# Two-layer graph network on 8 cores: where the engines jump, the order of the own part, the late list's tiles and the layout of the input buffers

## What was changed

All engines jump to their main body first, and what stood ahead of the jump (SyncE's loads, the constants, the first part of ScalarE) stands inside it; ScalarE loads its function table by hand. The load of w1_all goes from ScalarE's queue to SyncE's, behind xt. The matmul for the bound goes ahead of the one that needs w1_all. Three PSUM banks instead of four hold projections; the lists' results lie in bank 5. In the own part the first reach sums go ahead of the high parts on ScalarE and ahead of the low parts on VectorE, and TensorE's projections are spread between the own groups. The late list keeps the early list's comparisons and makes the other 20 tiles only; `valid` and `beyond` are made behind them. xt lies ahead of the own buffers in the arena, and the first gather into the arena no longer waits for the last own group and the mask.

```diff
--- before.py
+++ after.py
@@ -53,7 +53,7 @@
 WIDE = 3e38
 F_LIMIT = 30.0
 ACT_REACH = 3
-XW_BANK, XW_BANKS = 2, 4
+XW_BANK, XW_BANKS = 2, 3
 OWN_BANKS = (6, 7, 0, 1)
 OWN_ORDER = [*range(1, NQ), 0]
 CHAIN_AT = ((1, 3), (5, 7))
@@ -104,8 +104,8 @@
 
         arena = sb("arena", [P, max((REC_SLOTS - EARLY) * REC, IN_SLOTS * NB * OWN + N)], I32)
         early_rec = sb("early_rec", [P, EARLY * REC], I32)
-        own_in = arena[:, 0:IN_SLOTS * NB * OWN].rearrange("p (s b i) -> p s b i", s=IN_SLOTS, b=NB)
-        xt_sb = arena[:, IN_SLOTS * NB * OWN:IN_SLOTS * NB * OWN + N].bitcast(F32)
+        xt_sb = arena[:, 0:N].bitcast(F32)
+        own_in = arena[:, N:N + IN_SLOTS * NB * OWN].rearrange("p (s b i) -> p s b i", s=IN_SLOTS, b=NB)
 
         def rec_in(k):
 
@@ -219,8 +219,8 @@
         y_t_ps = ps[:, 6, 0:F]
         wh_ps = ps[:, 7, 0:F + 3]
         wa_ps = ps[:, 1, 0:2]
-        slot_ps = ps[:, 2, 0:NK]
-        count_ps = ps[:, 2, NK:NK + 1]
+        slot_ps = ps[:, 5, 0:NK]
+        count_ps = ps[:, 5, NK:NK + 1]
         f1_rows_ps = ps[:, 7, 0:OWN]
         f_far_ps = ps[0:1, 6, 0:P]
 
@@ -228,7 +228,7 @@
             return ps[:, t // ATT, t % ATT * HW + first:t % ATT * HW + last]
 
         bound_ps = ps[:, 0, 0:F]
-        index_ps = ps[:, 3, 0:NK]
+        index_ps = ps[:, 5, 2 * NK:3 * NK]
 
         w_landed, w1_landed, small_landed = sem("w_landed"), sem("w1_landed"), sem("small_landed")
         xt_landed = [sem(f"xt_landed{i}") for i in range(NQ // 2)]
@@ -248,7 +248,7 @@
             sem("parts_ready"))
         at_step, at_ready, index_made, index_ready, chunks_ready = (
             sem("at_step"), sem("at_ready"), sem("index_made"), sem("index_ready"), sem("chunks_ready"))
-        early_counted = sem("early_counted")
+        early_counted, beyond_ready = sem("early_counted"), sem("beyond_ready")
         own_summed = sem("own_summed")
         xb_own_ready, xb_ready = sem("xb_own_ready"), sem("xb_ready")
         binned, turned, copied_first, copied_last, aggregated = (
@@ -345,19 +345,21 @@
 
         @block.sync
         def _(sp):
-            sp.dma_start(w0t_sb[:], w0t).then_inc(w_landed, 16)
-            for i in range(NQ // 2):
-                sp.dma_start(xt_sb[:, i * 2 * GROUP:(i + 1) * 2 * GROUP], xt[i]).then_inc(
-                    xt_landed[i], 16)
-            for i, q in enumerate(OWN_ORDER):
-                if i >= IN_SLOTS:
-                    sp.wait_ge(own01_ready, i - IN_SLOTS + 1)
-                    sp.wait_ge(reach_ready, (i - IN_SLOTS + 1) * ACT_REACH)
-                    sp.wait_ge(reach_end_ready, i - IN_SLOTS + 1)
-                sp.dma_start(own_in[:, i % IN_SLOTS].rearrange("p b i -> p (b i)"), own_t[q]).then_inc(
-                    own_landed[i % IN_SLOTS], 16)
-
             sp.br("usual_SP")
+
+            def load():
+                sp.dma_start(w0t_sb[:], w0t).then_inc(w_landed, 16)
+                for i in range(NQ // 2):
+                    sp.dma_start(xt_sb[:, i * 2 * GROUP:(i + 1) * 2 * GROUP], xt[i]).then_inc(
+                        xt_landed[i], 16)
+                sp.dma_start(w1_all_sb[:, 0:2 * F + 2], w1_all).then_inc(w1_landed, 16)
+                for i, q in enumerate(OWN_ORDER):
+                    if i >= IN_SLOTS:
+                        sp.wait_ge(own01_ready, i - IN_SLOTS + 1)
+                        sp.wait_ge(reach_ready, (i - IN_SLOTS + 1) * ACT_REACH)
+                        sp.wait_ge(reach_end_ready, i - IN_SLOTS + 1)
+                    sp.dma_start(own_in[:, i % IN_SLOTS].rearrange("p b i -> p (b i)"), own_t[q]).then_inc(
+                        own_landed[i % IN_SLOTS], 16)
 
             def write_out(done):
 
@@ -369,6 +371,7 @@
                 sp.wait_ge(out_landed, 64)
                 sp.br("done_SP")
             with nc.body("usual_SP", valid_engines=[mybir.EngineType.SP]):
+                load()
                 write_out(0)
                 sp.wait_ge(wide_known, 1)
                 wide = sp.value_load(is_wide[0:1, 0:1], min_val=0, max_val=1)
@@ -378,24 +381,25 @@
 
         @block.gpsimd
...
+            def constants():
...
@@ -412,8 +416,6 @@
                 pool.indirect_dma_start(rec_in(k)[:, REC_FIRST:REC], None, rec_rest[:, :], where, **bound).then_inc(
                     rest_landed[s], 16)
 
-            pool.wait_ge(norm_consts, 2)
-
             def chain(c):
 
                 pool.wait_ge(vare_ready, c + 1)
@@ -424,6 +426,8 @@
 
 
             def first_gathers():
+                constants()
+                pool.wait_ge(norm_consts, 2)
                 pool.wait_ge(early_counted, 1)
                 pool.wait_ge(index_ready, 1)
                 n_early = pool.value_load(early_chunks[0:1, 0:1], min_val=0, max_val=EARLY_GROUPS * NB)
@@ -436,10 +440,12 @@
                     with pool.If(n_early < k + 1):
                         gather(k)
 
+                pool.wait_ge(own01_ready, NQ - 2)
+                pool.wait_ge(xw_made, NQ)
+                gather(EARLY)
                 pool.wait_ge(own01_ready, NQ)
-                pool.wait_ge(xw_made, NQ)
                 pool.wait_ge(mask_ready, OT)
-                for k in range(EARLY, REC_SLOTS):
+                for k in range(EARLY + 1, REC_SLOTS):
                     gather(k)
 
             def round_of(r, count, n):
@@ -472,13 +478,14 @@
 
         @block.scalar
         def _(act):
-            act.wait_ge(w_landed, 16)
-            nc.scalar.activation(w0_abs, w0t_sb[:], ACT.Abs).then_inc(x_top_ready, 1)
-            act.wait_ge(xt_landed[0], 16)
-            act.dma_start(w1_all_sb[:, 0:2 * F + 2], w1_all).then_inc(w1_landed, 16)
-            act.wait_ge(xt_landed[NQ // 2 - 1], 16)
-            act.dma_start(b_rows[:], b0.to_broadcast([P, F])).then_inc(small_landed, 16)
-            act.dma_start(x_own_sb[:], x_own).then_inc(small_landed, 16)
+            nc.scalar.preload_act_table(ACT.Exp)
+
+            def first_part():
+                act.wait_ge(w_landed, 16)
+                nc.scalar.activation(w0_abs, w0t_sb[:], ACT.Abs).then_inc(x_top_ready, 1)
+                act.wait_ge(xt_landed[NQ // 2 - 1], 16)
+                act.dma_start(b_rows[:], b0.to_broadcast([P, F])).then_inc(small_landed, 16)
+                act.dma_start(x_own_sb[:], x_own).then_inc(small_landed, 16)
 
             def high_part(q):
                 t = slice(q * NB, (q + 1) * NB)
@@ -498,14 +505,14 @@
                                          accum_out=reach[:, (q - 1) * NB + b:(q - 1) * NB + b + 1]).then_inc(reach_ready, 1)
 
             def own_part():
+                first_part()
+                find_reached(0)
                 act.wait_ge(ones_ready, 1)
                 act.wait_ge(scale_ready, 1)
-                for q in range(XW_BANKS):
-                    high_part(q)
-                for i in range(NQ - 1):
+                for i in range(1, NQ - 1):
+                    for q in ((2 * i - 2, 2 * i - 1) if i < 3 else (i + 1,)):
+                        high_part(q)
                     find_reached(i)
-                    if i + XW_BANKS < NQ:
-                        high_part(i + XW_BANKS)
 
             def chain_project(c):
 
@@ -643,35 +650,41 @@
 
             def list_nodes(late, tiles, chunks):
 
+                pe.wait_ge(slot_step, 3 * late + 2)
+                pe.wait_ge(at_step, 2 * late + 2)
+                known = late * EARLY_GROUPS * NB
                 for t in range(tiles):
-                    if t % LIST_TILES == 0:
-                        pe.wait_ge(at_ready, late * LISTS_EARLY + t // LIST_TILES + 1)
+                    if t >= known and (t - known) % LIST_TILES == 0:
+                        pe.wait_ge(at_ready, late * LISTS_EARLY + (t - known) // LIST_TILES + 1)
                     mm = nc.tensor.matmul(index_ps[:, 0:chunks], at_row[:, :, t], node_at[:, 0:chunks, t],
                                           start=(t == 0), stop=(t == tiles - 1))
                 mm.then_inc(index_made, 1)
 
-            pe.wait_ge(w_landed, 16)
             def own_part():
+                pe.wait_ge(w_landed, 16)
                 for q in range(XW_BANKS):
                     project_group(q)
+                pe.wait_ge(x_top_ready, 2)
+                nc.tensor.matmul(bound_ps, x_top_rows, w0_abs, start=True, stop=True).then_inc(bound_made, 1)
                 pe.wait_ge(w1_landed, 16)
                 nc.tensor.matmul(wa_ps, w1t_sb, a_sb, start=True, stop=True).then_inc(wa_made, 1)
-                pe.wait_ge(x_top_ready, 2)
-                nc.tensor.matmul(bound_ps, x_top_rows, w0_abs, start=True, stop=True).then_inc(bound_made, 1)
                 pe.wait_ge(consts, 2)
                 pe.wait_ge(ones_ready, 1)
                 pe.wait_ge(w1_ready, 1)
-                for q in range(XW_BANKS, NQ):
+                for q in (3, 4):
                     project_group(q)
-                for i in range(NQ - 1):
-                    if i == NQ - 2:
-                        number_slots(1, NK)
+                own_group(0)
```

(85 more changed lines are left out.)

## The program it belongs to

```python
def _L0_gnn_ref(x, adj, W, b):
    a = (adj == 1).astype(x.dtype)
    deg = jnp.sum(a, axis=1, keepdims=True)
    agg = jnp.einsum('ij,jf->if', a, x) / deg
    return agg @ W.T + b

def _L1_gnn_ref(h, adj, W, a):
    Wh = h @ W
    a1, a2 = (a[:F_OUT, 0], a[F_OUT:, 0])
    f1 = Wh @ a1
    f2 = Wh @ a2
    e = jax.nn.leaky_relu(f1[:, None] + f2[None, :], negative_slope=0.2)
    e = jnp.where(adj > 0, e, -9e15)
    return jax.nn.elu(jax.nn.softmax(e, axis=1) @ Wh)

x = _layernorm(x + _L0_gnn_ref(x, adj, L0_gnn_W, L0_gnn_b))
x = _layernorm(x + _L1_gnn_ref(x, adj, L1_gnn_W, L1_gnn_a))
```

## Baseline

| | before |
|---|---|
| time, median of 3 (lowest to highest) | 157.53 us (156.95 to 158.74) |
| profiled execution: span of the slowest core, beside the timed runs (no time of its own is given) | 157.8 us (cores 150.8 to 157.8), against 156.95, 157.53 and 158.74 us |
| PE / DVE / ACT / POOL busy | 74% / 75% / 41% / 40% |
| DMA moved, mean rate | 38.85 MB, 246 GB/s |
| bytes of the gathers (software queue) | 27.32 MB |
| chain that ended last: issue, DMA, DVE, POOL | 23%, 22%, 18%, 18% |

### One profiled run, no edit

How to read it: one execution, slowest core, us unless ns; L and a number is a source line. 1 busy time by engine, 2 the same in 40 slices (tenths; PEclk the granted TensorE clock), 3 DMA queues, 4 the chain that set the end, 5 groups by cost and what they waited for, 6 DMA issues and landing times.

```text
span 157.8 us, 2735 instructions; the slowest of 8 cores (150.8 to 157.8 us)
## 1 busy us (share of the span) xinstructions
PE 116.6 (74%) x903; PEld 102.3 (65%) x903; DVE 117.9 (75%) x302; ACT 65.3 (41%) x187; POOL 63.1 (40%) x68
## 2 busy tenths in 40 slices
PE   0019509976999289689479599999999989995800
PEld 0019409964788267478368479899998969994800
DVE  5166148599999898999595497898897689827592
ACT  4000053999700030364624715647274353556211
POOL 4000000200481087898838167969605134311012
PEclk9999985899599759999968959999999999998675
DMA  3899889999249999999999999999999840000002
GB/s 52 282 292 319 230 221 364 343 297 311 108 153 315 291 332 350 325 356 308 341 342 335 338 330 340 339 335 321 344 351 319 328 160 0 4 0 0 0 0 69
DMA packets 6070, 38.85 MB, mean 246 GB/s; under 512 B 860, under 2 KB 1500, under 8 KB 2140
## 3 DMA queue, kind: packets, MB, share of 16 engines
q0 software_dynamic: 3456, 27.32, 51.5%
q1 hardware_dynamic: 2016, 10.68, 21.5%
q10 hardware_dynamic: 576, 0.59, 1.6%
HBM read 40.11 MB, written 0.26 MB: 256 GB/s over the span
## 4 chain that ended last, share of the span: by engine, by line
issue 23%; DMA 22%; DVE 18%; POOL 18%; PE 10%; ACT 5%; SPq 1%; ACTq 1%; POOLq 1%; DVEq 0%
DMA early_rec<-rec_rest,index 16%; DMA arena<-xt 6%; POOL arena L410 5%; POOL arena L412 4%; DVE own L865 4%; PE ps L737 4%; PE ps L719 3%; DVE weights L919 3%; POOL xb L450 2%; POOL early_rec L410 2%; DVE reach L872 2%; ACT xparts L486 2%; POOL rstd L422 2%; DVE xparts L858 1%; POOL early_rec L412 1%
## 5 line engine op out<-in xcount | busy, mean ns | idle before, releaser
L719 PE MATMUL ps<-xparts,a01t 128*128 128x257 f16 x384 | 51.6, 285 | 2.8 <-ACT a01t L534 2.7
L719 PEld LDWEIGHTS ps<-xparts,a01t 128*128 128x128 fp8e5 x384 | 39.0, 102 | 9.7 <-issue 2.2
L422 POOL TENSOR_TENSOR rstd<-vare,minus_half 128x1 f32<-128x1 f32 x16 | 23.1, 1492 | 31.0 <-DVE vare L985 31.0
L534 ACT ACTIVATE a01t<-ps 128x512 f32<-128x512 f32 x24 | 13.7, 597 | 29.2 <-PE ps L705 28.8
L619 PE MATMUL ps<-w0t_sb,arena 128*128 128x128 f32 x64 | 12.4, 382 | 15.6 <-issue 11.2
L619 PEld LDWEIGHTS ps<-w0t_sb,arena 128*128 128x128 f32 x64 | 12.0, 294 | 15.8 <-issue 15.8
L705 PE MATMUL ps<-ident,a 128*128 128x128 f32 x96 | 14.8, 288 | 7.9 <-DVE a L1003 5.3
L630 PE MATMUL ps<-xparts,own 128*128 128x257 f16 x128 | 16.7, 292 | 2.2 <-DVE own L865 2.2
L705 PEld LDWEIGHTS ps<-ident,a 128*128 128x128 f32 x96 | 11.4, 147 | 9.5 <-DVE a L1003 6.6
L630 PEld LDWEIGHTS ps<-xparts,own 128*128 128x128 fp8e5 x128 | 13.0, 104 | 5.1 <-DVE own L865 2.6
L497 ACT ACTIVATE a<-arena 128x512 int8<-128x512 int32 x21 | 13.0, 619 | 2.9 <-issue 2.7
(11 more groups left out here) (132 smaller groups left out, 204.1 us busy)
## 6 DMA issues: line engine op xcount, KB each, us to landing
arena<-own_t SPq DMA_DIRECT2D x8, 1024.0 KB, 14.7
arena<-xt SPq DMA_DIRECT2D x4, 512.0 KB, 8.0
x_own_sb<-x_own ACTq DMA_DIRECT2D x1, 256.0 KB, 14.7
w_all_sb<-w_all ACTq DMA_DIRECT2D x1, 129.0 KB, 11.2
out<-arena SPq DMA_DIRECT2D x1, 128.0 KB, 1.8
out<-arena ACTq DMA_DIRECT2D x1, 128.0 KB, 2.0
arena<-rec_first,index POOLq DMA_INDIRECT x6, 22.6
arena<-rec_rest,index POOLq DMA_INDIRECT x6, 23.7
```

What stands on the lines that cost most here:

```text
L422: nc.gpsimd.tensor_tensor(rstd[:, c % OT:c % OT + 1], vare[:, c % OT:c % OT + 1], minus_half[:, 0:1], ALU.pow).then_inc(rstd_ready, 1)
L534: nc.scalar.activation(a01t[:, k % 2, half * N // 8:(half + 1) * N // 8].bitcast(F32), ps[:, 2 + half, :], ACT.Copy).then_inc(copied, 1)
L719: mm = nc.tensor.matmul(ps[:, 4 + k % 2, 0:XW], a01t_tiles[:, k % 2, q, :, b], xparts[:, q * NB + b, :], start=(q == 0 and b == 0), stop=( ...
```

## Timing with the edit

Change in run time: -2.9%.

The changed kernel takes 153.36 us (median of 6 runs, 153.05 to 154.15), against 157.89 us before (median of 6, 156.95 to 158.74). The ratio is 0.971, with a 95% interval of 0.968 to 0.975: 4.5 us faster.

What follows compares the result with a forecast made beforehand. Before 55 us the late jump, then gathers waiting for the early list, were taken as limits; from 60 us, full DMA. Sum: 157.5 - 4.9 (hole) - 0.6 (start) = 152.0 us, 8 in 10 between 148.8 and 155.6 us.

Steps and rivals of the forecast that it cites:

- a stream of DMA with one hole: Whole run: DMA engines full from 60 us, idle around 40 to 48 us; filling that gap ends the run earlier.
- The term for the hole: Windows of 40 to 48 us: idle DMA time filled by earlier gathers, 0.89 x 4 + 0.33 x 4 = 4.9 us.
- The term for a better filled start: Start of the run: DMA slightly better filled, perhaps another 0.6 us, an estimate.
- I expect no new hole: Late list: needed only after two early records, some 14 us of DMA, and one of four comparison steps shorter.
- start on the own groups 4 to 5 us earlier: Own part: ScalarE and VectorE begin some 4 to 5 us earlier; this head start is not counted in the sum.
- The early index did stand before the sixth own group landed: Own part: early index expected before the sixth own tile has landed; no separate size.
- the gathers followed the own loads without a gap: After the own loads: gathers expected to follow with no idle DMA between; no separate size.
- three things at once: Own part: jumps before first waits, scale free of second weights, sums and early list before most scaling bring the earlier start.
- The rival: Own part: issue stall returns while DMA is full, late index too late; about 161 us; slower by over 1%: 0.07.

## Review

### Why the prediction was right, and where it was not

A gather loads the records of listed nodes. The first two gathers need the early list, those into the arena the late list. VectorE makes the late list last: it needs the reach sums of the first seven own groups, and in VectorE's order it stands behind the eighth group too, although it does not use it.

The main cause of the 4.5 us is the DMA stream: its idle time before 60 us fell from 9.2 to 4.3 us mainly because the first gathers go out at 33.75 instead of 41.60 us. With these gathers held back to 45.4 us and everything else of the change in place, the kernel took 162.44 us, 5.4% (8.3 us) more than the changed one, for 8.1 us more of idle DMA before 60 us. The gathers go out earlier because two things together let ScalarE and VectorE start earlier: all engines jump to their main body before the first loads, and the scale no longer waits for the second weights. These two alone, without the rest of the change, gave the ratio 0.970, against 0.971 for all of it.

- The reading that the run is a stream of DMA with one hole, and that filling the hole ends it earlier, held. Over eight kernels, the time moved with the idle DMA of the slowest core to within 0.5 us in five of the seven comparisons and 0.8 and 1.3 us in the others. The stream's rate from 60 to 100 us was 323 to 338 GB/s on these cores; that is not quite constant, and each per cent of it is some 0.6 us over the 63 us of stream behind 60 us.
- The term for the hole, 4.9 us, was sized right where it was read: the windows of 40 to 48 us, 0.11 and 0.67 full before, are 0.95 and 1.01 full after, which is 4.7 us. The term for a better filled start, 0.6 us and no more than an estimate, came out larger: idle time before 36 us fell from 4.0 to 2.9 us. Both together would have been 5.8 us; 4.9 us came, since a new hole took about 1 us back. The forecast gain was 5.5 us, the measured one 4.5 us.
- The step that failed is "I expect no new hole". The slowest core after has one of 1.1 us at 52 to 56 us. The prediction reckoned that the late list had some 14 us, while the two early records were loaded, and that this was enough. On that core the late index stands at 48.92 us, 15.2 us after the first gather, the first gather into the arena goes out only at 50.31 us, and GpSimd is through with issuing it at 53.10 us, when the DMA engines have already run dry (0.52 busy from 53 to 54 us). Part of the lateness is a wait that the prediction left out: VectorE waits 2.24 us for the eighth own group before it places the late list, and that load shares the DMA engines with the early gathers. The sharing accounts for some 2 us of the load's 12.86 us: with the first gathers held back it took 10.9 us on the slowest core (7.6 to 11.4 us on the eight), and VectorE did not wait. With the list put ahead of that group the index came 2.2 us earlier, the hole closed, and the kernel took 152.53 us, 0.8 us less (1.5 us less by the ratios to the kernel before on each chip); the forecast was 152.0 us, and 153.36 us was measured. The closed hole alone does not explain all of this step.
- The prediction said that ScalarE and VectorE would start on the own groups 4 to 5 us earlier. They start 7.5 and 8.4 us earlier: ScalarE at 16.48 instead of 23.93 us, VectorE at 16.74 instead of 25.09 us. ScalarE's first scaling, which stands behind that work now, is at 18.33 instead of 21.64 us. The size of the head start was not in the sum, so this miss cost the forecast nothing. The early index did stand before the sixth own group landed (30.79 against about 33.5 us), and the gathers followed the own loads without a gap.
- It laid this to three things at once: jumps, scale and the new order of the own part. The runs part them. The jumps alone gave a ratio of 0.998 and everything but the jumps 0.997; jumps and the scale's path together gave 0.970, all of the change's gain. Before, two things ended close together: on the slowest core the scale, behind the second weights, stood at 20.0 us and ScalarE began at 21.6 us; on the eight cores it began 0.2 to 1.8 us behind the scale. Taking away one left the other. With the jumps alone the scale even came later, at 22.4 us, since TensorE waited until 20.27 us for the second weights (18.24 us before). So the first two are needed together, and the new order is not needed for the gain.
- The new order of the own part may even cost something, which the shorter late list pays back. With the early list placed before VectorE comes to the third own group, VectorE takes the step that frees that group's buffer at 27.0 to 29.7 us on the eight cores of the changed kernel, and the last own load goes out at 28.3 to 30.9 us; with the old order and the same start they are at 25.2 to 27.2 and 26.5 to 28.6 us. VectorE then waits for the last group on six of eight cores, against two with the old order. With the late list made whole again under the new order the kernel took 156.35 us (ratio 0.981), while the kernel with the old order, jumps, scale's path and the whole late list took 154.19 us on the same chip (0.970). The two also differ in banks, layout and the waits of the first gather into the arena, so that the order causes this difference was read from the traces and not tried by itself.
- The rival, a stall that returns inside the own part while DMA is full, did not come about in the changed kernel. It is real all the same: with the jumps late and the new order kept, ScalarE stood still for 4.48 us in the middle of the own part, put down to "issue", and the kernel before, with late jumps too, has such a stall of 2.70 us before 27.37 us. In the kernels with early jumps there is none. Its price in the prediction was about 161 us; 157.5 us and half of the 8.2 us make 161.6.

How the early jump helps is told by the chain of waits. In the kernel before it holds 8.20 us of "issue" (time in which the engine waited for nothing that the profile shows), right behind ScalarE's last DMA issue and its jump:

```profile
12.70 0.59 ACTq L481
13.35 8.20 issue
```

Of these 8.20 us only the last 1.6 us lie behind the scale, for which ScalarE would have had to wait anyway.

With the jumps late and the rest changed, ScalarE is in "issue" until 18.97 us although the scale stands at 17.1 us; with them ahead, ScalarE's and TensorE's first waits end on data or on a result. The Trainium skill, Runtime: NRT & Kernel Launch, section Instruction fetch mechanics, says that a taken branch to a target outside the window at hand makes the engine fetch code by DMA before it goes on. By that rule, the traces agree: the stall behind the late jump is long (8.2 us) where the DMA engines carry loads, while with the jump at the very start GpSimd and VectorE do their first work inside the body at 4.33 and 4.75 us (the same work at 0.80 and 0.90 us in the kernel before, ahead of the jump) and SyncE at 0.95 us. That the fetch's own transfer is what took so long is not shown by a row, nor is the cause of the 4.48 us, which do not lie behind a jump of their own.

### What to carry to other kernels

Where two waits end within 2 us of each other, taking away either shows nothing, so an ablation of one half at a time says that both are worthless; try the pair before dropping them. When the tail of a run is a saturated DMA stream, count the stream's idle time and not the engines' head start, and look at which load still under way is pushed back by the transfers that fill a hole. Jump into the main body before the first large loads are under way; here that paid only together with the earlier scale.

### What the hardware showed that was not expected

A gather's issue on GpSimd takes 0.93 to 0.95 us at its shortest, but the first one into the arena took 1.97 us before and 2.78 to 2.79 us after, on all eight cores. In both kernels it ended 0.1 us behind a row of VectorE's `tensor_scalar` steps over 128x2048 elements that ran beside it. Timeline of the kernel before:

```profile
54.02 1.22 DVE L997 TENSOR_SCALAR a<-early_rec 128x2048 fp8e5<-128x2048 int32 x1
54.91 1.97 POOL L410 DMA_INDIRECT arena<-rec_first,index  x1 [6.91 <-DVE mask L954]
...
55.55 1.22 DVE L1003 TENSOR_SCALAR a<-early_rec 128x2048 fp8e5<-128x2048 int32 x1
```

And of the kernel after:

```profile
50.23 1.22 DVE L1014 TENSOR_SCALAR a<-early_rec 128x2048 fp8e5<-128x2048 int32 x1
50.31 2.79 POOL L414 DMA_INDIRECT arena<-rec_first,index  x1 [10.10 <-issue]
...
51.36 0.48 DVE L1017 TENSOR_SCALAR mask<-early_rec,valid 128x512 fp8e5<-128x512 int32 x1
...
51.76 1.22 DVE L1020 TENSOR_SCALAR a<-early_rec 128x2048 fp8e5<-128x2048 int32 x1
...
53.36 0.93 POOL L416 DMA_INDIRECT arena<-rec_rest,index  x1 [0.27 <-issue]
```

The gather ends at 53.10 us, VectorE's last step at 52.98 us, and the second gather, with no such step beside it, takes 0.93 us. The Trainium skill, SBUF — State Buffer, section Who interferes with whom, has VectorE's `tensor_scalar` in its two-port modes and GpSimd share one pair of ports, whoever is second being blocked; the rows agree with a block, with 1.85 us as its price here. The kernel with the first gathers held back bears it out: there the early records have not landed, VectorE is idle from 49.5 to 55.07 us, and the same gather is issued in 0.94 us (0.93 to 0.94 us on the eight cores).

```profile
51.87 0.94 POOL L414 DMA_INDIRECT arena<-rec_first,index  x1 [0.30 <-issue]
```

The longer issue comes just ahead of the hole at 52 to 56 us; what a shorter one would give there was not tried.
